# A graph kernel: source maxima one ring later and ahead of the update, the carry one border later, row loads on ScalarE's queue

### What is the reference?

```python
# 6250 nodes, 106250 edges sorted by dst, 128 features
h = x
for _ in range(10):                                   # propagation
    h = 0.9 * segment_sum(norm[:, None] * h[src], dst) + 0.1 * x
x = layernorm(x + relu(h))
seg = concatenate([src, dst])                         # attention over edge rows
raw = (x @ w_n)[seg] + concatenate([edge @ w_e] * 2) + b
score = leaky_relu(raw, 0.2)
m = segment_max(score, seg)
ex = exp(score - m[seg])
att = ex / segment_sum(ex, seg)[seg]
agg = segment_sum(att[:, None] * concatenate([edge, edge]), seg)
out = layernorm(x + where(deg > 0, gelu(agg), x))
```

### Which lines change?

- A slot's work now sits at even ring positions in both last steps. The first round of the first of them has none, so that a slot's transpose on TensorE comes one ring of windows after its reduction. On VectorE and TensorE a slot's work stands ahead of the window's own.
- The segment maxima are split in three: the scan, the masks of the outer ids (behind the first two one-hots), and the carry, which moves to the border of the last two steps, with GpSimd's part of it. The tiles of the masks move to a spare area.
- TensorE may begin a step's first window before the last update of the step before; it waits for that update ahead of the last of the window's 49 matmuls.
- In the window stage the two row loads are issued by ScalarE, in the middle of its 19 weights, instead of by SyncE.

```diff
-        def steps(eng, body, chunk=None, after_list=None, between=None, with_slots=None):
-
-
-
-
-
-            def one_step(step, par, chunk_at, body=body, slot_at=lambda half, u, b: ()):
+        def steps(eng, body, chunk=None, after_list=None, between=None, halfway=None, with_slots=None):
+
+
+
+
+
+            def one_step(step, par, chunk_at, body=body, slot_at=lambda half, u, b: (), peel=(0, 0)):
                 def nb_windows(half, u):
                     i = half * 2 + u
                     for b in range(NB):
@@ -888,11 +892,16 @@
                     for u in range(2):
                         chunk_at(half, u, stride)
                         nb_windows(half, u)
-                if rounds // 2 > 1:
-                    with eng.Fori(0, rounds // 2) as half:
-                        two_rounds(half)
-                elif rounds // 2:
-                    two_rounds(0)
+                first, end = min(peel[0], rounds // 2), max(0, rounds // 2 - peel[1])
+                for half in range(first):
+                    two_rounds(half)
+                if end - first > 1:
...
+                if par and halfway:
+                    halfway(eng)
                 one_step(LIST_STEPS + 1 + par, par, lambda half, u, size: None, with_slots or body,
-                         (lambda half, u, b: (slot_of(par, half, u, b),)) if with_slots else (lambda half, u, b: ()))
+                         (lambda half, u, b: (slot_of(par, half, u, b),)) if with_slots else (lambda half, u, b: ()),
+                         (1 - par, par))
...
+        PER_ROUND = (NB + 1) // 2
+        FIRST = (rounds - 1) * PER_ROUND
+        IN_STEPS = min(W, FIRST + rounds * PER_ROUND)
+
         def slot_of(par, half, u, b):
 
-            if b % 2 != par:
+            if half is None or b % 2:
                 return None
-            per = (NB + 1 - par) // 2
-            before = par * ((NB + 1) // 2 * rounds + (W % NB + 1) // 2)
-            if half is None:
-                n = before + per * rounds + b // 2
-                return Slot(n, n % 2, n // 2)
-            n = before + per * u + b // 2
-            return Slot(half * (2 * per) + n, n % 2, half * per + n // 2)
-
-        def all_slots(eng, body):
-
-            pairs = (W - 2) // 2
-            with eng.Fori(0, pairs) as i:
-                for u in range(2):
-                    body(Slot(i * 2 + u, u, i))
-            for q in range(2 * pairs, W):
+            n = (FIRST if par else -PER_ROUND) + u * PER_ROUND + b // 2
+            a = Slot(half * (2 * PER_ROUND) + n, n % 2, half * PER_ROUND + n // 2)
+            if isinstance(half, int) and not 0 <= a.q < W:
+                return None
+            return a
...
-            value, owner, breaks = count[:, :], k["end1"][0], k["end1"][1]
-            first, final, last1, c_row = (ends_row[0:1, i, :] for i in range(4))
-
             ch.add(eng.memset(breaks[:, 0:1], 0.0))
             ch.link(eng.tensor_tensor(breaks[:, 1:s.ET], owner[:, 1:s.ET], owner[:, 0:s.ET - 1], ALU.not_equal))
             ch.link(eng.tensor_scalar(breaks, breaks, -BIG, None, ALU.mult))
-            eng.tensor_tensor_scan(owner, breaks, value, -BIG, ALU.add, ALU.max).then_inc(seg_scanned, 1)
-
+            eng.tensor_tensor_scan(owner, breaks, count[:, :], -BIG, ALU.add, ALU.max).then_inc(seg_scanned, 1)
+
+        def segment_masks(eng):
+
+            ch = Chain(eng, seg_dve)
+            ch.n = 3
             eng.wait_ge(seg_ends, 32)
             ch.add(eng.tensor_copy(first, outer[:, 0, :]))
             ch.link(eng.tensor_copy(final, outer[:, 1, :]))
-            ch.add(eng.memset(c_row[:, 0:1], -BIG))
-            ch.link(eng.tensor_tensor(c_row[:, 1:EP], first[:, 1:EP], final[:, 0:EP - 1], ALU.not_equal))
+            ch.add(eng.memset(apart[:, 0:1], 1.0))
+            ch.link(eng.tensor_tensor(apart[:, 1:EP], first[:, 1:EP], final[:, 0:EP - 1], ALU.not_equal))
             ch.link(eng.tensor_tensor(first, first, final, ALU.not_equal))
-            ch.link(eng.tensor_tensor(first, first, c_row, ALU.max))
-            ch.link(eng.tensor_scalar(first, first, -BIG, None, ALU.mult))
-            ch.link(eng.tensor_scalar(c_row[:, 1:EP], c_row[:, 1:EP], -BIG, None, ALU.mult))
+            ch.link(eng.tensor_tensor(first, first, apart, ALU.max))
+            ch.link(eng.tensor_scalar(joint, first, -BIG, None, ALU.mult))
+            eng.tensor_scalar(apart, apart, -BIG, None, ALU.mult).then_inc(seg_masked, 1)
+
+        def carry_in(eng):
+
+            ch = Chain(eng, seg_dve)
+            ch.n = 10
+            eng.wait_ge(seg_masked, 1)
             eng.wait_ge(seg_row, 32)
-            ch.link(eng.tensor_tensor_scan(final, first, last1, -BIG, ALU.add, ALU.max))
-            ch.link(eng.tensor_tensor(c_row[:, 1:EP], c_row[:, 1:EP], final[:, 0:EP - 1], ALU.add))
-            eng.tensor_scalar(c_row, c_row, -BIG, None, ALU.max).then_inc(seg_carried, 1)
-            start_src(eng)
+            ch.link(eng.tensor_tensor_scan(last1, joint, last1, -BIG, ALU.add, ALU.max))
+            ch.link(eng.tensor_tensor(apart[:, 1:EP], apart[:, 1:EP], last1[:, 0:EP - 1], ALU.add))
+            eng.tensor_scalar(apart, apart, -BIG, None, ALU.max).then_inc(seg_carried, 1)
             eng.wait_ge(seg_col, 32)
-            eng.tensor_tensor_scan(owner, breaks, value, carry[:, 0:1], ALU.add, ALU.max).then_inc(seg_ready, 1)
-
-        def carry_over(eng):
+            eng.tensor_tensor_scan(owner, breaks, count[:, :], carry[:, 0:1], ALU.add, ALU.max).then_inc(seg_ready, 1)
+
+        def last_maxima(eng):
...
+            all_rowed(eng)
             eng.wait_ge(most_ready, 1)
             eng.partition_all_reduce(all_most[:, :], most[:, :], P, bass.bass_isa.ReduceOp.max).then_inc(most_all, 1)
             eng.sem_inc(src_named, 2)
-            all_rowed(eng)
             for q in range(2):
                 load_src_rows(eng, Slot(q, q, 0))
-            carry_over(eng)
-            eng.wait_ge(seg_saved, 16 * len(s.PARTS))
-
-            def load_and_fetch(a):
-                if a.plus(2).within():
-                    load_src_rows(eng, a.plus(2))
-                fetch_best(eng, a.q)
+            last_maxima(eng)
+            fetched_best = 0
             for q in range(W):
-                load_and_fetch(Slot(q, q % 2, q // 2))
+                if q == FIRST:
+                    carry_over(eng)
+                if q + 2 < W:
+                    load_src_rows(eng, Slot(q + 2, q % 2, q // 2 + 1))
+                if q == FIRST:
+                    eng.wait_ge(seg_saved, 16 * len(s.PARTS))
+                while q >= FIRST and fetched_best < W and (fetched_best < 2 * (q - FIRST + 1) or q == W - 1):
+                    fetch_best(eng, fetched_best)
+                    fetched_best = fetched_best + 1
...
+            eng.sem_inc(updated, 2)
             eng.sem_inc(src_ready, 2)
             eng.sem_inc(src_best_in, 1)
             for b in range(NB):
@@ -1240,22 +1269,25 @@
                 eng.sem_inc(added[b], 1)
             with eng.If(is_dense(eng)):
                 def body(step, par, j, b, visit):
-                    eng.wait_ge(updated, step * W + 1)
+                    eng.wait_ge(updated, step * W + (1 if b == 0 else 2))
                     eng.wait_ge(loaded[b], 16 * (visit + 1))
                     eng.wait_ge(added[b], visit + 1)
                     out = psum[b][:, 0:2 * P]
 
                     eng.sem_inc(begun_m, 1)
                     for w in range(W):
+                        if b == 0 and w == W - 1:
+                            eng.wait_ge(updated, step * W + 2)
+                            eng.sem_inc(begun_m, 1)
                         m = eng.matmul(out, matrix[b][:, w, :], pieces[par][:, w, :], start=w == 0, stop=w == W - 1)
                     m.then_inc(summed[b], 1)
 
                 def with_slot(step, par, j, b, visit, a):
-                    body(step, par, j, b, visit)
                     if a:
                         turn_src(eng, a.q, a.par)
+                    body(step, par, j, b, visit)
                 steps(eng, body, with_slots=with_slot)
-                for q in range(W, W + 2):
+                for q in range(IN_STEPS, W + 2):
...
-                eng.wait_ge(seg_col, 16)
+                eng.wait_ge(seg_masked, 1)
...
                 segment_maxima(eng)
+                start_src(eng)
+                segment_masks(eng)
...
 
                 def with_slot(step, par, j, b, visit, a):
-                    body(step, par, j, b, visit)
                     if a:
                         src_work(a)
-
-                steps(eng, body, lambda *chunk: fill(eng, *chunk), lambda: finish_slots(eng), after_edges, with_slot)
+                    body(step, par, j, b, visit)
+
+                steps(eng, body, lambda *chunk: fill(eng, *chunk), lambda: finish_slots(eng), after_edges,
+                      carry_in, with_slot)
+                for q in range(IN_STEPS, W):
```

(128 more changed lines are left out.)

### What did one profiled run look like?

How to read it: one execution, slowest core, us unless ns; L and a number is a source line. 1 busy time by engine, 2 the same in 40 slices (tenths; PEclk the granted TensorE clock), 3 DMA queues, 4 the chain that set the end, 5 groups by cost and what they waited for, 6 DMA issues and landing times. The chain is left out here.

```text
span 4049.5 us, 88109 instructions
## 1 busy us (share of the span) xinstructions
PE 3445.4 (85%) x32109; PEld 3131.4 (77%) x32109; DVE 2348.0 (58%) x5041; ACT 1211.5 (30%) x3450; POOL 1229.2 (30%) x996
## 2 busy tenths in 40 slices
PE   2199997999999999999999999599999158888782
PEld 2188886888888888888788888478888158888782
DVE  8588885885344344333333433366666757667667
ACT  7388881000000000000000000255555034444442
POOL 0300000005667666666666766311111000000000
PEclk9999998999999999999999999799999579888886
DMA  3055556457778878777778888567665177777771
GB/s 109 9 214 247 247 247 257 150 164 218 237 253 276 243 241 266 233 257 250 227 243 248 270 265 249 183 250 270 245 252 196 33 284 272 272 272 272 272 253 38
DMA packets 240435, 909.80 MB, mean 225 GB/s; under 512 B 82690, under 2 KB 105270, under 8 KB 209096
## 3 DMA queue, kind: packets, MB, share of 16 engines
q1 hardware_dynamic: 156228, 727.97, 51.5%
q0 software_dynamic: 77344, 122.22, 9.5%
q10 hardware_dynamic: 6630, 56.53, 4.7%
HBM read 671.12 MB, written 234.54 MB: 224 GB/s over the span
## 5 line engine op out<-in xcount | busy, mean ns | idle before, releaser
L1250 PE MATMUL z_ps<-v_pieces,space 128*128 128x256 f16 x21609 | 2394.1, 274 | 61.7 <-DMA space<-adjacency 37.5
L1250 PEld LDWEIGHTS z_ps<-v_pieces,space 128*128 128x128 fp8e4 x21609 | 2126.9, 98 | 322.7 <-issue 64.5
L1156 POOL DMA_INDIRECT edge_list_src<-stage,place x850 | 1083.4, 1275 | 820.5 <-issue 820.5
L1323 DVE SCALAR_TENSOR_TENSOR v_z<-z_ps,k_keep,z_part 128x128 f32 (+1 forms) x441 | 154.7, 351 | 997.7 <-ACT z_part L1287 993.3
L1287 ACT ACTIVATE z_part<-z_ps,k_keep 128x128 f32<-128x128 f32 x441 | 154.9, 362 | 1850.1 <-PE z_ps L1250 1438.3
L733 ACT ACTIVATE a_matrix<-a_ps 128x784 fp8e4<-128x784 f32 x392 | 323.0, 825 | 65.5 <-PE a_ps L693 39.7
L704 PE MATMUL a_psz<-v_pieces,a_matrix 128*128 128x256 f16 x2401 | 324.1, 272 | 9.2 <-issue 7.5
L2010 PE MATMUL w_ps_sum<-w_rows_s,w_weights 128*128 128x129 f32 x1862 | 279.8, 316 | 8.7 <-ACT w_weights L1955 8.7
L1955 ACT ACTIVATE w_weights<-w_hot,w_weight 128x128 f32<-128x128 bf16 x931 | 277.4, 387 | 2.0 <-ACT w_weight L1960 0.5
L2010 PEld LDWEIGHTS w_ps_sum<-w_rows_s,w_weights 128*128 128x128 f32 x1862 | 268.1, 230 | 9.3 <-ACT w_weights L1955 9.3
L704 PEld LDWEIGHTS a_psz<-v_pieces,a_matrix 128*128 128x128 fp8e4 x2401 | 226.2, 97 | 38.8 <-issue 19.4
(11 more groups left out here) (312 smaller groups left out, 2381.6 us busy)
## 6 DMA issues: line engine op xcount, KB each, us to landing
space<-adjacency SPq DMA_DIRECT2D x441, 784.0 KB, 11.1
edge_list_src<-zeros SPq DMA_DIRECT2D x49, 1263.5 KB, 6.0
stage<-edge_list_src POOLq DMA_DIRECT2D x49, 1263.5 KB, 7.1
w_rows_s<-edge_list_src SPq DMA_DIRECT2D x49, 1263.5 KB, 7.2
w_rows_d<-edge_list_dst SPq DMA_DIRECT2D x49, 1263.5 KB, 9.5
edge_list_dst<-stage ACTq DMA_DIRECT2D x36, 1163.8 KB
stage<-in_edge_attr_dram SPq DMA_DIRECT2D x36, 1120.0 KB
adjacency<-a_matrix SPq DMA_DIRECT2D x49, 784.0 KB
```

The lines of the kernel that those rows point to most:

```text
L1156: eng.indirect_dma_start(k["list"][1], bass.IndirectOffsetOnAxis(ap=place[b][:, e:e + 1], axis=0), stage[b][:, e, :], None).then_inc(scatt ...
L1250: m = eng.matmul(out, matrix[b][:, w, :], pieces[par][:, w, :], start=w == 0, stop=w == W - 1)
L1323: eng.scalar_tensor_tensor(now, psum[b][:, 0:P], k["keep"][:, bass.ds(j, 1)], part[b][:, :], ALU.mult, ALU.add).then_inc(added[b], 1)
```

### What were the times without the change?

| | |
|---|---|
| time, median of 3 runs | 4053.0 us (4046.64 to 4055.57) |
| profiled execution, its time and span | 4051.34 us, 4049.5 us |
| TensorE matmul busy | 3445.4 us (85%) |
| VectorE busy | 2348.0 us (58%) |
| ScalarE busy | 1211.5 us (30%) |
| GpSimd busy | 1229.2 us (30%) |
| granted TensorE clock, mean | 0.94 |
| HBM traffic | 224 GB/s over the span |

### What was predicted before the run?

TensorE was taken to bound the propagation steps; in the window stage VectorE waits for spread tiles queued behind row loads. 4053 - 45 (propagation) - 50 (window stage) = 3958 us, 8 times in 10 between 3900 and 4015.

### Faster or slower?

The edit saved 1.6% of the run time.

The changed kernel takes 3983.52 us (median of 4 runs, 3979.47 to 3989.92) where the kernel before took 4050.57 us beside it: a ratio of 0.9835, 95% interval 0.9816 to 0.9855, or 67 us less. The prediction was 3958 us.

The account below looks back on a forecast made before the run.

Parts of the forecast that it names:

- The border ahead of step 8 gives 15 us: Border of the last two propagation steps: work between 2581.41 and 2599.68, except masks and perhaps one-hots, leaves VectorE's path; some 15 us.
- The carry costs nothing at the next border: Next border of the propagation steps: the carry runs behind a ring of seven finished windows and should cost nothing.
- The other waits for transposes, 20 us, go because of the ring: Propagation: TensorE's other waits for the maxima's transposes, 20 us, should go, each transpose coming a ring after its reduction.
- Starting a step before the last update gives 12 us: Propagation steps: starting before the last update lands takes most of the 14.7 us of waits for v_pieces, say 12.
- The row loads on another queue give 50 us: Window stage: loads no longer hold up bounce and spread; a quarter of VectorE's 191 us of waits goes, 50 us.
- the sharing: Window stage: loads and spread share DMA engines, slowing the spread; at worst waits of 353 us, about 4215 us; slower 0.07.
- The propagation was put at 45 us: Propagation steps: border, transpose waits and early step start together save about 45 us of TensorE's standing still.

### Why was the prediction right in direction and range, and where its sum was off?

The main cause of the 67 us lies in one propagation step, the first of the last two, where TensorE stands less for results of VectorE: the step takes 289 instead of 346 us. The move of the row loads alone, in the kernel before, gave 12 us (ratio 0.997, 0.996 to 0.998). In the trace the propagation's matmuls are nine steps of 2401, of which steps 8 and 9 are the last two, with the slots. From the first matmul of a step to the first of the next, the last step to its last matmul, in us:

| kernel | steps 1 to 7 | step 8 | step 9 |
|---|---|---|---|
| before | 1881.3 | 346.2 | 265.7 |
| before, row loads moved | 1885.0 | 345.9 | 265.8 |
| changed | 1876.0 | 289.4 | 274.6 |
| changed, row loads moved back | 1878.7 | 294.0 | 275.4 |
| changed, row loads behind the bounce | 1877.8 | 288.8 | 273.4 |
| changed, half of the rows | 1875.3 | 294.2 | 274.2 |
| changed, transposes not a ring later | 1876.8 | 311.0 | 272.4 |
| changed, carry put back | 1877.8 | 295.1 | 264.6 |

Step 8 became shorter in two parts. With the delay by a ring alone taken out of the changed kernel, it takes 311.0 us instead of 288.8 to 294.2: the delay is worth 17 to 22 us there, 12 to 20 us of the whole propagation, and some 24 us of the kernel by the two ratios (0.9894 against 0.9835). At the border ahead of step 8 TensorE stood 45.68 us before, three windows into the step; with every transpose a ring of windows later it first works through all seven windows of the ring and then stands 21.9 to 27.4 us in four profiles; with the delay taken out it stands 40.67 us.

The larger part, 35 us (346.2 to 311.0), came without that delay. In TensorE's time it is 5 us less at the border, 15.9 us of six short waits for transposes in the middle of the step (18.3 to 2.4 us), 4.5 us of a wait for the last pieces at its end, and 9.2 us of busy time on the same matmuls (276.0 to 266.8 us). The busy time goes with the waits: before, six windows of the step took TensorE 6.88 to 8.16 us instead of about 5.5, one behind the wait at the border, one behind a wait of 2.08 us at the step's start and four behind four of the six short waits; in the changed kernel, with or without the delay, there is one, behind the border. Behind the wait of 3.32 us the granted clock was 0.70 over 5 us, and a little later 1.00.

That the six waits went because a slot's work now stands ahead of the update is argued, not shown. In the middle of the step two of the changes act: that order, and GpSimd's fetches of the targets' highest scores, which moved into the last step behind the carry. Neither was run by itself.

The steps of the prediction, one by one:

- *The border ahead of step 8 gives 15 us, because the carry leaves VectorE's path to its first update.* From GpSimd's reduction of the scores, which the one-hots wait for, to that update the path fell from 28.3 to between 19.2 and 20.2 us, so 8 to 9 us, of which the carry is 5 to 6: with it put back, the path is 25.2 us. The reading of the rows was off. What was to leave, from 2581.41 to 2599.68, held ScalarE's first score, 5.80 us in front of the update, which stays; the one-hots then wait for their row loads, and the score now waits for the masks as well (released by line 1057 in the profile). TensorE's wait at this border fell by 18 to 24 us, but 13 to 19 us of that belong to the ring: the prediction saw that a transpose now comes a ring later, and counted it only for the later waits, not for this one.
- *The carry costs nothing at the next border.* Wrong. With the carry there, step 9 takes 272.4 to 275.4 us; with it put back, 264.6 us, and before the change 265.7 us. TensorE waits 1.72 and 5.20 us for transposes right behind it. The move of the carry won nothing: with it put back the time is 3990.64 us, ratio 0.9843 against 0.9835, no difference that the runs can show.
- *The other waits for transposes, 20 us, go because of the ring.* They go, but for the 6.9 us just named and a last one of 1.9 us behind the steps. The reason is another: without the ring the six in step 8 were as good as gone, with 2.4 us left of 18.3. The 6 us of busy time that went with four of them were not in the sum.
- *Starting a step before the last update gives 12 us.* The 14.7 us of waits for the last pieces are gone, but the waits for adjacency tiles rise from 37.5 to 45.4 us, and to between 45.4 and 49.7 us in all the runs with this change. In steps 1 to 7 the change does nothing else, and they take 3 to 10 us less in six profiles with it than in two without; with the 4.5 us at the end of step 8 the term is some 7 to 14 us. It was about right.
- *The row loads on another queue give 50 us.* This is the term that was mis-sized: moved alone, the loads gave 12 us. It was one quarter of VectorE's 191 us of waits for the spread tiles, taken as if the queue held the bounce (5 KB of row places through DRAM) and the spread up. Issued within 1.5 us behind the first row load, the bounce took a median of 7.9 us on the loads' queue and 7.7 us on its own; issued ahead of the loads it took 1.44 us. With 36 of 49 windows loading about half of the rows, the queues unchanged, the waits fell from 175.8 to 92.6 us and the stage from 685.6 to 603.7 us. So it is the bytes in flight, some 3.8 MB per window (two loads of 1263.5 KB, two spreads of 640 KB), that hold the bounce and the spread up, and moving a part of them to another queue moves no fewer bytes. The prediction named the sharing and priced it too low. Whether the DMA engines or the memory behind them set the pace, no run tells.

The Trainium skill says the same in its page "DMA: Bandwidth & Descriptors", section "Issuing engines are not separate DMA queues": DMAs started by different engines run on the same 16 DMA engines and interleave, and starting them on several saves only the issuing time. This case's trace agrees, with the bounce at 7.7 instead of 7.9 us at the same place behind the loads, and 12 us of 4053 won.

Holding the loads back until the bounce had landed did not help either: the waits for the spread tiles fell from 175.8 to 19.0 us, but VectorE then waited 97.2 us for the rows, TensorE 72.3 us for ScalarE, and the kernel took 4011.03 us, against 3983.52. There the wait for one transfer that was taken away came back as a wait for another.

That the forecast came as near as 3958 to 3983.52 us is in part luck. The propagation was put at 45 us and gave 53 in the two profiles, from terms of other sizes and for other reasons: a ring's worth at the border and the busy time were not in the sum, the carry's price at the second border neither.

What stays open: the 35 us of step 8 that are left without the ring come from the order of the slots ahead of the updates, the shorter path at the border and the early start of the steps, and of these only the early start can be read by itself, in the steps that have nothing else.

### What carries over to other kernels?

Where an in-order engine stands at a result of a slower one, ask first how much other work it could do before it has to ask: requests put a whole ring later were worth 12 to 20 us of the propagation here, and moving 5 to 6 us of carry from the slower engine's path to a later border gave nothing that the runs show. Count short waits that come back in every round as well: six of 2.3 to 4.0 us cost 18.3 us, and some 6 us more went with them in slower matmuls. Before a transfer is moved to another queue, look at what it waits behind: if a small transfer is slow because big ones are in flight, another queue changes little (12 us here), and fewer bytes change much (the stage was 82 us shorter with half of the rows in 36 windows). And an engine that starts sooner meets the next limit, here the adjacency tile's load, so that a wait in a list is not what its removal gives: 14.7 us of waits for the last pieces came with 8 us more of waits for that load, and 18.3 us of waits for transposes with 6 us fewer of busy time.

### What did the runs show of the hardware that had not been expected?

A 5 KB transfer on a queue of its own took 7.48 us when it was issued 1 us after the first of two loads of 1263.5 KB on another queue, and 1.44 us when issued ahead of them. I had expected it to pass them. In the windows where it was issued within 1.5 us behind the first load the median was 7.7 us, no better than the 7.9 us on the loads' own queue.

Short waits of TensorE were followed by a lower granted clock, but not all of them. In the kernel before, the mean over the 5 us behind waits of 2.08, 2.32, 3.32, 3.73 and 3.98 us was 0.66 to 0.70, with 30 to 33 matmuls in place of 49; behind waits of 2.34 and 2.62 us it was 1.00, with 44 and 45.
